# Feed forward: another order of ScalarE's work in a slot, and a copy of the normalising factor

### What does this kernel compute?

```python
# in _L0_attn_ref, x being the mixer's result with its residual
h = _rmsnorm(x, norm2_w)
return x + (jax.nn.gelu(h @ ff_w1 + ff_b1) @ ff_w2 + ff_b2)
...
h = h + _L0_attn_ref(_layernorm(h, axis=-1), ...)
h = h + _L0_ffn_ref(_layernorm(h, axis=-1), ...)
...
# in _L0_ffn_ref
logits = xf.astype(jnp.float32) @ gate_w.T
probs = jax.nn.softmax(logits, axis=-1)
top_p, top_i = jax.lax.top_k(probs, TOP_K)
...
buf = jnp.zeros((E * cap + 1, Dx), x.dtype).at[safe].set(x_rep)
...
z = 2.0 * buf
z = z * jax.lax.rsqrt(jnp.mean(z * z, axis=-1, keepdims=True) + EPS)
```

### What does the change do?

ScalarE's list gets a new order: `scaled` moves from the end to the third place, and `zrow` moves from ahead of the GELUs to behind them. VectorE copies q, when it has come, into a tile that keeps it for all groups, and `zrow` reads the factor from there. The wait for `z` at the head of GpSimd's `norm` is dropped.

```diff
+        q_kept = sb("q_kept", [L, NT])
...
         # gpsimd, norm
         eng.wait_ge(e["stats"], done(g))
-        eng.wait_ge(e["z"], done(g - 2))
         eng.wait_ge(e["x3"], done(g - 2))
...
         # scalar, zrow
         for j in range(GT4):
-            ins = scaled_wide(eng, z[:, p, j, :], x3[:, p, j, :], q[:, p, j:j + 1])
+            ins = scaled_wide(eng, z[:, p, j, :], x3[:, p, j, :], q_kept[:, bass.ds(g * GT4 + j, 1)])
...
-turns(eng, NG, [(0, squares), (1, kept), (3, x3_kept), (4, zrow), (1, gelu), (4, weights), (0, scaled)], peeled=2)
+turns(eng, NG, [(0, squares), (1, kept), (0, scaled), (3, x3_kept), (1, gelu), (4, zrow), (4, weights)], peeled=2)
...
         # vector, centred
         eng.reciprocal(unscale[:, at], q[:, p, :]).then_inc(s_unscale, 1)
+        eng.tensor_copy(q_kept[:, at], q[:, p, :])
```

### Where does the old version spend its time?

How to read it: one execution, slowest core, us unless ns; L and a number is a source line. 1 busy time by engine, 2 the same in 40 slices (tenths; PEclk the granted TensorE clock), 3 DMA queues, 4 the chain that set the end, 5 groups by cost and what they waited for, 6 DMA issues and landing times. The chain is left out here.

```text
span 3710.6 us, 64851 instructions
## 1 busy us (share of the span) xinstructions
PE 3177.6 (86%) x17496; PEld 2608.8 (70%) x17496; DVE 2179.1 (59%) x6852; ACT 1134.5 (31%) x3219; POOL 1878.4 (51%) x2517
## 2 busy tenths in 40 slices
PE   8966617999999989999977888888289999999998
PEld 7962215767676767676656888888178888888887
DVE  1124477878787878777632666665355555555554
ACT  0003313444443444344324555554111111111111
POOL 1004333666565656566523677766635455535544
PEclk9985657999999999999978999999599999999999
DMA  7655510000010001000012333332334343433333
GB/s 247 240 179 157 150 29 14 25 26 25 23 27 24 25 25 26 23 25 25 25 34 61 83 96 97 92 90 71 85 75 77 61 71 73 74 60 65 65 62 46
DMA packets 215625, 257.97 MB, mean 70 GB/s; under 512 B 44626, under 2 KB 192115, under 8 KB 214323
## 3 DMA queue, kind: packets, MB, share of 16 engines
q1 hardware_dynamic: 114241, 113.95, 11.4%
q0 software_dynamic: 51200, 64.02, 10.3%
q10 hardware_dynamic: 49937, 77.23, 6.0%
HBM read 116.77 MB, written 140.41 MB: 69 GB/s over the span
## 5 line engine op out<-in xcount | busy, mean ns | idle before, releaser
L1728 POOL DMA_INDIRECT out_rows<-ex_ans,ex_token x256 | 398.9, 1558 | 497.2 <-DVE ex_ans L1820 386.0
L1774 ACT ACTIVATE ex_sil<-ex_bank 128x512 f32<-128x512 f32 x256 | 153.3, 599 | 871.1 <-PE ex_bank L1847 871.1
L1859 PE MATMUL ex_bank<-ex_w,ex_ht 128*128 128x192 f32 x2048 | 342.9, 326 | 0.0
L1859 PEld LDWEIGHTS ex_bank<-ex_w,ex_ht 128*128 128x128 f32 x2048 | 336.0, 190 | 4.9
L1793 DVE TENSOR_TENSOR ex_ht<-ex_sil,ex_bank 128x512 f32<-128x512 f32 x256 | 174.4, 684 | 205.6 <-ACT ex_sil L1774 205.6
L727 POOL TENSOR_TENSOR mx_rn<-mx_rs,mx_half 120x12 f32<-120x12 f32 x112 | 283.3, 2530 | 21.2 <-POOL mx_rs L724 21.2
L992 DVE SCALAR_TENSOR_TENSOR mx_cv<-mx_vb,mx_cw,mx_cv 128x120 f32<-128x120 f32 x1008 | 290.5, 340 | 0.9
L1362 POOL DMA_INDIRECT slots<-ff_z,ff_sidx x224 | 227.8, 1017 | 100.1 <-issue 87.1
L1575 PE MATMUL ff_bank<-ff_w,ff_gt 128*120 128x192 f32 x1344 | 246.7, 348 | 0.0
L1575 PEld LDWEIGHTS ff_bank<-ff_w,ff_gt 128*120 128x120 f32 x1344 | 241.6, 199 | 0.0
L1847 PE MATMUL ex_bank<-ex_zt_low_rest,ex_w_head 128*128 128x512 f32 x512 | 208.1, 406 | 7.5 <-issue 7.5
(11 more groups left out here) (250 smaller groups left out, 7680.2 us busy)
## 6 DMA issues: line engine op xcount, KB each, us to landing
slots<-tk_empty ACTq DMA_DIRECT2D x8, 4224.0 KB, 14.0
ex_z<-slots SPq DMA_DIRECT2D x64, 528.0 KB, 4.3
nm_h<-h_rows SPq DMA_DIRECT2D x28, 360.0 KB, 4.2
x_rows<-nm_x ACTq DMA_DIRECT2D x28, 360.0 KB, 4.8
x_t<-nm_xts ACTq DMA_DIRECT2D x28, 360.0 KB, 5.2
mx_xts<-x_t SPq DMA_DIRECT2D x112, 90.0 KB, 2.4
mx_xin<-x_rows SPq DMA_DIRECT2D x112, 90.0 KB, 1.9
x_rows<-mx_x ACTq DMA_DIRECT2D x112, 90.0 KB, 1.8
```

The lines of the kernel that those rows point to most:

```text
L1728: eng.indirect_dma_start(out=out[:, :], out_offset=IndirectOffsetOnAxis(ap=token[:, p, j:j + 1], axis=0), in_=ans[:, p, j, :], in_offset=N ...
L1774: eng.activation(sil[:, f % 2, :], bank[2 + 2 * (f % 2)][:, :], ACT.Silu).then_inc(e["silu"], 1)
L1859: ins = eng.matmul(o, ht[:, p, f, 128 * j:128 * j + 128], w2[:, px, f, :], start=(f == 0), stop=(f == NH - 1))
```

### What were the times without the change?

| | before |
|---|---|
| time, median of 3 runs | 3707.77 us (3702.65 to 3719.6) |
| profiled execution: its own time | 3712.76 us |
| profiled execution: span of the profile | 3710.6 us |
| TensorE matmul busy, of the span | 86% |
| VectorE busy | 59% |
| GpSimd busy | 51% |
| ScalarE busy | 31% |
| writes to tile z of feed forward, first and last start | 2028.3 and 2631.4 us |
| in 2250 to 2450 us: PE, DVE, ACT, POOL busy | 172.69, 123.21, 106.64, 141.41 us |
| granted TensorE clock in 2250 to 2450 us | 0.96 |

### Faster or slower?

Run time went down by 1.1%.

The changed kernel takes 3672.6 us, median of four runs (3659.64 to 3681.97), against 3713.68 us before (3702.65 to 3721.23, now also four runs). The ratio is 0.9886, with a 95% interval of 0.9861 to 0.9911, that is 41 us less. The profiled execution took 3675.12 us, its span is 3673.3 us.

A forecast was written before the change was run, and what follows sets the result against it. TensorE's two ScalarE waits (3.03 us a slot) would lose their cause, then GpSimd's 21.64 us would set a 21.7 us slot; 1.4 us less in some 27 slots makes 38 us, so 3670 us, between 3650 and 3698.

The forecast's parts named there:

- TensorE with two waits sets the pace before: Feed-forward stage: TensorE nearly fills a slot, standing still 1.85 us for the first GELU and 1.18 us for scaled rows.
- A slot of 23.1 us before: Feed-forward stage before the change: its 28 slots repeat every 23.1 us, read from 2300.09 to 2323.22.
- The changed slot takes 21.7 us: Feed-forward stage after the change: a slot expected at 21.7 us, 1.4 us less than before.
- GpSimd needs 21.64 us from its first sum (hx) to the end of r: GpSimd in a feed-forward slot: 21.64 us of its own (2300.01 to 2321.65), so it sets the pace after the change.
- 0.7 us of the wait for the GELU stays: TensorE's first-GELU wait: scaled (2.4 us) and x3 copy (1.0 us) follow r, GELU starts near 2325.1, some 0.7 us stays.
- Some 27 slots gain 1.4 us each, 38 us: Feed-forward stage: of 28 slots some 27 gain 1.4 us each, 38 us for the kernel.
- The extra copy and the late centred rows cost nothing: VectorE: the extra copy and the later centred rows fall into its idle time.
- The strongest way to the other side: Late r chains scaled, x3 copy and GELUs; GpSimd awaits h2; slot 23.5 us, kernel 3720 us; slower by over 0.5%: 0.05.

### Why the time came out as predicted, and which steps did not

The cause of the gain is the order of ScalarE's work, as predicted. ScalarE has three pieces here that matter: the slots' rows (eight activations, which GpSimd scatters a slot later), the scaled rows (eight activations of the factor r from GpSimd, the input of the first product) and the GELUs, behind which TensorE goes on. Before, TensorE waited 1.85 us in every slot for the first GELU, behind the slots' rows, and 1.2 us for the scaled rows. With the slots' rows moved behind the GELUs, and the scaled rows left last, the kernel took 3677.35 us, 0.9899 of before (0.987 to 0.9928); the whole change has 3672.6 us and 0.9886 (0.9861 to 0.9911), so the two are not told apart. With the scaled rows moved ahead alone it took 3708.84 us, 0.9967 of before. So the slots' rows are the main cause. GpSimd starts one r for each of the 28 groups; the 21 slots from the seventh r to the last took 474.9 us before, 447.2 us with the slots' rows moved alone, 486.0 us with the scaled rows moved alone, and 457.5 us with both. In these slots the second move cost time, and it earned it back at the start of the stage.

Point by point:

- **TensorE with two waits sets the pace before: right.** With half of the indirect DMAs left out of the kernel before, GpSimd had 6.3 us a slot to spare, and the slots took 22.9 us, no less.
- **A slot of 23.1 us before: mis-sized.** That was one of the longer slots. Most take 23.2 or 21.5 us, and 21 of them average 22.6 us. The two rows of one slot could not show it.
- **The changed slot takes 21.7 us: right as an average, wrong as a picture.** It measured 21.8 us over 21 slots, made mostly of slots of 20.6 us and of pairs of 25.5 and 18.8 us.
- **GpSimd needs 21.64 us from its first sum (hx) to the end of r, and so sets a slot of 21.7 us: mis-sized.** In a slot of the changed kernel without a wait it took 20.70 us (2323.57 to 2344.27). The stretch that the prediction read held a gap of 1.85 us ahead of the first indirect DMA, for which GpSimd waited on VectorE's places (each row's place in the slots); where these come in time, that gap is 0.80 to 0.89 us. Four starts of r in the kernel before already lay 20.6 to 20.7 us behind the one before.
- **0.7 us of the wait for the GELU stays: this step failed.** From 2200 to 2500 us 30.4 us in 14 slots stayed, 2.2 us a slot, in eight pieces of up to 6.5 us. The step's own numbers give less than 0.7 us: r ends at 2321.65, 3.4 us of scaled rows and copy follow, and a GELU at 2325.05 in place of 2326.47 (one slot behind 2303.34) takes 1.4 of the 1.85 us away. The prediction took r's time from one slot of before, in which TensorE was late itself. In the changed kernel TensorE runs ahead, while r still comes behind eight indirect DMAs, and everything between r and the GELU (2.4 us of scaled rows, 0.9 us of copy) is exposed. With r computed between the fourth and the fifth indirect DMA these waits vanished, the starts of r in the 21 slots lay 20.7 to 20.8 us apart but for one, and the kernel took 3654.07 us, 0.9835 of before (0.9805 to 0.9865).
- **Some 27 slots gain 1.4 us each, 38 us: the sum was right, its parts were not, and that is luck.** By the profiled executions 21 slots gained 0.8 us each, 17.3 us where the forecast has 29. The six intervals ahead of them gained 19.6 us, and the stretch from the last r to TensorE's last transposes for the second half of the stage 9.1 us. At the start GpSimd has no indirect DMAs yet, r comes early, and the scaled rows, once they stand ahead of the GELUs, no longer hold TensorE up, which had waited 3.08 us in each of two of those slots. With the scaled rows moved alone that first part took 102.7 us, with the slots' rows moved alone 116.3 us, before 118.6 us, with both 98.9 us. Two errors met: the middle was forecast too well and the ends too badly. The stage gained 46 us in these executions, and 8.7 us were lost ahead of it (6.4 us, by spread alone, as nothing there differs) and behind it.
- **The extra copy and the late centred rows cost nothing: right as far as the trace shows.** VectorE waited 59.8 us for ScalarE's slots' rows in 14 slots, and in exchange its wait for ScalarE's copies of the transposed input fell from 58.2 us in 14 to 8.8 us in 14. From 2200 to 2500 us no wait of TensorE for the centred rows is listed.
- **The strongest way to the other side came half true.** It said that r, the scaled rows, ScalarE's copy of the transposed x3 and the GELUs would run one behind another and that GpSimd would then wait in turn for h2, VectorE's sum behind the second product. That happened, in every second slot of the middle, and gave 22.25 us on average instead of 23.5 us, since the slot behind each long one was short.

The prediction did not price the wait that the change drops, GpSimd's for z (the tile of the slots' rows) ahead of its factors. In the kernel before none of GpSimd's waits from 2200 to 2500 us was for z; with the scaled rows moved alone, and that wait kept, GpSimd waited 15.1 us for z in 11 slots. So this part of the change may be what lets the scaled rows stand ahead without a loss. Neither the dropped wait nor the copy of q was run alone.

Why the good slots of 20.6 us turned into pairs is only read from the trace: ahead of the first long slot TensorE's clock was 0.57 on average from 2108 to 2112 us, and GpSimd then waited 1.04 us for h2. Whether that started it was not tried.

### What carries over to other kernels?

When a piece of work is moved ahead of the one that an engine waits for, ask when the moved piece's own input arrives, and on which engine's queue it stands behind something long. Moving only the piece that nobody needed yet (the slots' rows) gave 0.9899 of the time before, adding the other move (the scaled rows) 0.9886, which is no difference clear of the intervals, and bringing that move's input r forward 0.9835. Look also at the other waits on a piece that a move delays: moving the scaled rows alone gave 0.9967, with GpSimd waiting up to 2.2 us a slot for the slots' rows, which the move had delayed. Read a steady stage from many slots and its first and last slots by themselves: here the start and end, some nine slots' worth, gave more (28.7 us) than the 21 slots between them (17.3 us).

### What did the runs show of the hardware?

TensorE's clock fell without TensorE standing still for long. In the changed kernel with half of the indirect DMAs left out, some 1 us stretches of one slot (the stretch, its length, busy us and instructions of PE, PEld, DVE, ACT and POOL, the granted TensorE clock, the DMA share and GB/s):

```profile
2268.00:2269.00 1.00, 1.00 (x12) 1.00 (x11) 0.86 (x6) 1.00 (x4) 0.92 (x1) 1.00 1.03 242
2269.00:2270.00 1.00, 0.55 (x6) 0.46 (x6) 0.89 (x8) 1.00 (x5) 0.23 (x1) 1.00 0.34 79
2270.00:2271.00 1.00, 1.00 (x8) 1.00 (x8) 0.14 (x3) 1.00 (x5) 0.00 (x0) 0.58 0.00 0
2271.00:2272.00 1.00, 1.00 (x7) 1.00 (x6) 1.00 (x5) 1.00 (x7) 0.84 (x1) 0.50 0.00 0
...
2274.00:2275.00 1.00, 1.00 (x8) 1.00 (x7) 0.93 (x3) 0.00 (x0) 0.89 (x1) 1.00 0.47 127
```

and what TensorE did before the fall (start us, us, engine, line, operation, and in brackets the idle time before it):

```profile
2267.57 1.75 PE L1585 MATMUL ff_bank<-ff_gate,ff_x3t 96*120 96x8 f32 x16
2269.77 0.40 PE L1594 MATMUL ff_bank<-ff_both,ff_before 120*120 120x32 f32 x2 [0.45 <-DVE ff_sidx L1523]
```

Sixteen matmuls of 8 columns and 0.45 us of idle time came before, then the clock went from 1.00 to 0.50, its levels of 2.4 and 1.2 GHz, for about 3 us. The Trainium skill, "TensorE: Matmul & The Clock Gate", section "What's actually happening", says that a gate sets the array's clock to one of two states by how busy the array has been; the two levels agree with this trace (1.00 and 0.50). Part of what a removed wait brings goes to the clock: over the 21 slots from the seventh to the last r TensorE was idle for 63.8 us before and for 9.2 us in that run, 54.6 us less, while the stretch became 49.8 us shorter, TensorE's busy time having grown from 411.1 to 415.9 us.

A small copy of VectorE was held up while GpSimd computed a large sum. Two executions of one line in the changed kernel (start us, us, engine, line, operation):

```profile
2304.27 1.68 DVE L1505 COPY ff_run<-ff_run 120x8 f32<-120x8 f32 x1
...
2323.01 0.14 DVE L1505 COPY ff_run<-ff_run 120x8 f32<-120x8 f32 x1
```

The GpSimd sum beside the first:

```profile
2304.08 1.85 POOL L1338 TENSOR_TENSOR ff_hx<-ff_hx,ff_b 120x768 f32<-120x768 f32 x1 [0.18 <-POOL ff_hx L1337]
```

The first copy ended at 2305.95, the sum at 2305.93; the second copy ran before such a sum began (2323.57). The Trainium skill, "GPSIMD Engine Reference", section "8. Key points", says that GpSimd shares its SBUF interfaces with VectorE and contends with some of its instructions; this trace agrees, with 1.68 against 0.14 us. It matters here because VectorE's places stand behind that copy, and GpSimd's first indirect DMA behind the places: in the 21 slots from the seventh to the last r the copy took 1.64 to 1.69 us in eight, and the gap ahead of the first indirect DMA was 1.68 to 1.91 us in these eight and 0.80 to 0.89 us in the others.
